# Gate folded into the output weights, row scaling moved into a ternary stage of one block

## The diff under test

The gate of the attention output is multiplied into the output weights of each pair on GpSimd, ahead of their split into a high and a low part; `yacc` then needs only the scaling by `rms`. One operation per tile on VectorE scales and adds the saved row (`scale_rows`): four tiles at the end of the decay layer, the other twelve in the first group of the ternary stage. The residual additions of GpSimd go. The product for the ternary sums moves behind eight projections of pair 4. The ternary stage becomes one block over all four groups with counting semaphores; the last group's four tiles get a bank each, and are finished and stored one by one.

```
@@ class Ahead
+    def saved_rows(self, v_all, t):
+        half = TILES // 2
+        if t < half:
+            return self.raw[:].rearrange("p k (a n) -> p (k a) n", n=D)[:, t, :]
+        return v_all[:, t - half, :]
+    def scale_rows(self, v_all, x, t):
+        return self.nc.vector.scalar_tensor_tensor(x[:, t, :], x[:, t, :], self.rms[:, 1, t:t + 1],
+                                                   self.saved_rows(v_all, t), ALU.mult, ALU.add)
@@ decay_layer, sync
-                sp.wait_ge(sem["o"], count(PAIRS, 0, 0))
+                sp.wait_ge(sem["sc"], count(PAIRS, 0, 0))
+                sp.wait_ge(sem["qd"], count(PAIRS, 0, 0))
                 sp.wait_ge(sem["saved"], 16)
-                sp.dma_start(v[:, TILES // 2:, :], x_dram[:, TILES // 2:, :]).then_inc(sem["saved"], 16)
+                sp.dma_start(feed.v_all[:, 0:TILES // 2, :], x_dram[:, TILES // 2:, :]).then_inc(sem["saved"], 16)
@@ decay_layer, scalar
-                    a.wait_ge(sem["wo"], 16 * (pr + 1))
+                    a.wait_ge(sem["wog"], pr + 1)
                     nc.scalar.copy(wo[0][:], wo_raw[:]).then_inc(sem["woh"], 1)
@@ decay_layer, tensor
                         pe.wait_ge(sem["wlqk"], pr)
+                        for item in wide("k", 0) + wide("q", 0):
+                            project(pr, item)
                         if pr == ROUND_FROM:
                             pe.wait_ge(sem["tsum"], 1)
                             pe.wait_ge(sem["yadd"], SHARES * (pr - 1))
                             nc.tensor.matmul(share_bank(0)[:, 0:3], tslice[:, 0:P], tsum[:], start=True, stop=True)\
                                 .then_inc(sem["tall"], 1)
-                        for item in wide("k", 0) + wide("q", 0):
-                            project(pr, item)
@@ decay_layer, gpsimd
                     outs(pr, 0)
+                    gp.wait_ge(sem["wo"], 16 * (pr + 1))
+                    nc.gpsimd.tensor_tensor(wo_raw[:], wo_raw[:], gates[:, 1, 0:1, :].to_broadcast([P, 2, D]),
+                                            ALU.mult).then_inc(sem["wog"], 1)
                     decay_queries(pr, 1)
...
-                for m in range(2, 4):
-                    add_saved(m)
                 gp.wait_ge(sem["lhigh"], 2)
                 nc.gpsimd.tensor_tensor(hT[1][:, 1, cols(0)], h_last[:, 1, :], hT[0][:, 1, cols(0)].bitcast(F32),
                                         ALU.subtract)
-                for m in range(4, SHARES):
-                    add_saved(m)
@@ decay_layer, vector
-                finish(0)
+                add_share(LAST, 0)
+                add_share(LAST, 1)
+                invert(0)
                 ve.wait_ge(sem["saved"], 16)
-                ve.wait_ge(sem["fin"], GT)
-                for m in range(2):
-                    at = slice(2 * m, 2 * m + 2)
-                    chain.did(nc.vector.tensor_tensor(x[:, at, :], yacc[:, at, :], saved_rows(m), ALU.add))
+                ve.wait_ge(sem["rr"], 1)
+                ve.wait_ge(sem["yadd"], SHARES * LAST + 2)
+                for t in range(GT):
+                    chain.did(ahead.scale_rows(feed.v_all, x, t))
...
-                finish(1)
+                add_share(LAST, 2)
+                add_share(LAST, 3)
...
-                finish(2)
+                add_share(LAST, 4)
+                add_share(LAST, 5)
+                for q in range(1, GROUPS):
+                    invert(q)
+                add_share(LAST, 6)
                 ve.wait_ge(sem["lhigh"], 1)
                 nc.vector.tensor_tensor(hT[1][:, 0, cols(0)], h_last[:, 0, :], hT[0][:, 0, cols(0)].bitcast(F32),
                                         ALU.subtract)
-                finish(3)
+                add_share(LAST, 7)
@@ ternary_ffn
-        turn(0, first=True)
-        with nc.Fori(1, GROUPS - 1) as g:
-            turn(g)
-        turn(GROUPS - 1, last=True)
+        LAST_ROUNDS = [(0, range(KE - 1)), (1, range(KE - 1)), (0, (KE - 1,)), (1, (KE - 1,)), (2, range(KE)),
+                       (3, range(KE))]
+        def down_bank(g, t):
+            if g < LAST:
+                return bank[6 + t // 2][:, (t % 2) * D:(t % 2 + 1) * D]
+            return (bank[6], bank[7], bank[0], bank[1])[t][:, 0:D]
...
+        with nc.Block() as block:
...
+                for g in range(GROUPS):
+                    norm.nth = g + 1
                     for e in range(KE):
...
+                        if e in (1, 3) and g:
+                            finish(g - 1, e // 2)
+                        if g == 0 and e != 5:
+                            some = {0: (4, 5), 1: (6, 7), 2: (8, 9), 3: (10, 11), 4: (), 6: (12, 13), 7: (14, 15)}[e]
+                            for t in some:
+                                chain.did(ahead.scale_rows(feed.v_all, x, t))
...
+                for t in range(GT):
+                    finish_tile(t)
```

More of the change, by code:

```diff
@@ L1468, in __init__ @@
         self.std = sb("std", [P, 2, GT])
+        self.rms = sb("rms", [P, 2, TILES])
         self.ident, self.eps, self.hT = ident, eps, hT
@@ L1583, in decay_layer @@
         ones = sb("ones", [P, 1])
-        rms = sb("rms", [P, 2, TILES])
+        rms = ahead.rms
         reps = sb("reps", [P, 1])
@@ L1594, in decay_layer @@
                     "raw", "wo", "small", "dec", "decm", "vec", "proj", "evac", "ktr", "ktok", "qd", "dl", "st", "sc",
-                    "sm", "o", "oT", "sq", "ssum", "g", "og", "ogh", "ogl", "y", "yadd", "saved", "ss", "rt", "rr", "fin", "xfin",
+                    "sm", "o", "oT", "sq", "ssum", "g", "og", "ogh", "ogl", "y", "yadd", "saved", "ss", "rt", "rr", "wog",
                     "whqk", "whv", "whg", "wlqk", "wlv", "wlg", "woh", "wol", "tin", "tabs", "tsum", "tall", "tlow",
@@ L2125, in scale_weights @@
                     nc.vector.memset(tsum[:], 0.0).then_inc(sem["tall"], 1)
[L2127 to L2131, removed]
                 mask_decays(0)
@@ L2172, in _, with invert @@
                                                 ALU.subtract).then_inc(sem["wlg"], 1)
-                def finish(q):
-                    add_share(LAST, 2 * q)
-                    add_share(LAST, 2 * q + 1)
+                def invert(q):
                     ve.wait_ge(sem["rt"], q + 1)
                     nc.vector.reciprocal(rms[:, 1, tiles(q)], rms[:, 0, tiles(q)]).then_inc(sem["rr"], 1)
-                    ve.wait_ge(sem["rr"], q + 1)
-                    scale_share(2 * q)
-                    scale_share(2 * q + 1)
-                finish(0)
+                add_share(LAST, 0)
+                add_share(LAST, 1)
+                invert(0)
                 ve.wait_ge(sem["saved"], 16)
-                ve.wait_ge(sem["fin"], GT)
-                for m in range(2):
-                    at = slice(2 * m, 2 * m + 2)
-                    chain.did(nc.vector.tensor_tensor(x[:, at, :], yacc[:, at, :], saved_rows(m), ALU.add))
+                ve.wait_ge(sem["rr"], 1)
+                ve.wait_ge(sem["yadd"], SHARES * LAST + 2)
+                for t in range(GT):
+                    chain.did(ahead.scale_rows(feed.v_all, x, t))
                 chain.settle()
@@ L2207, in _, with ternary_ffn @@
                                         ALU.subtract)
-                finish(3)
+                add_share(LAST, 7)
         sem.clear()
-def ternary_ffn(nc, bank, x, ahead, hT, tern_dram, ident, eps, mods, gates, out):
+def ternary_ffn(nc, bank, x, feed, ahead, hT, tern_dram, ident, eps, mods, gates, out):
     with ExitStack() as c:
@@ L2227, in ternary_ffn @@
         sem = Stage(nc, c, "tf", *LN_SEMS, "up", "gate", "silu",
-                    "hid", "hidh", "hidl", "store", "xdone")
+                    "hid", "hidh", "hidl", "store", "xdone", "lo", "down")
         wu, wg = ahead.w
         wd = down
-        rows = lambda g: x[:, bass.ds(g * GT, GT), :]
-        parts = lambda g: [part[:, :, bass.ds(g * GN, GN)] for part in hT]
-        factor, shift = mods[:, 1, 1, 1, :], mods[:, 1, 1, 0, :]
[L2235 to L2255, removed]
-                    high, low_ = parts(g)
-                    if first:
-                        pe.wait_ge(ahead.sem["tern0"], 16)
-                        pe.wait_ge(ahead.sem["tern1"], 16)
-                    for e in range(KE):
[L2261 to L2270, removed]
-                        pe.wait_ge(ahead.sem["tern2"], 16)
[L2272 to L2281, removed]
@@ new lines, in ternary_ffn @@
+        rows = lambda g: x[:, g * GT:(g + 1) * GT, :]
+        parts = lambda g: [part[:, :, g * GN:(g + 1) * GN] for part in hT]
+        LAST = GROUPS - 1
+        ROUNDS = [(0, range(KE - 1)), (2, range(KE - 1)), (0, (KE - 1,)), (2, (KE - 1,)), (1, range(KE)), (3, range(KE))]
+        LAST_ROUNDS = [(0, range(KE - 1)), (1, range(KE - 1)), (0, (KE - 1,)), (1, (KE - 1,)), (2, range(KE)),
[4 more added lines that the diff above has]
+            return (bank[6], bank[7], bank[0], bank[1])[t][:, 0:D]
@@ new lines, in ternary_ffn, with _, lift, grow @@
```

(147 more changed lines are left out.)

6 lines of the change are left out of this document (removed).

## The program it belongs to

```
# decaying attention, x is 2048 x 256, 16 heads of 128
out = scan over blocks(silu(x @ Wqkv.T))          # 2048 x 2048
rms = rsqrt(mean(out * out, axis=-1) + eps)       # one number per row
attn = (sigmoid(x @ Wg.T) * (out * rms * norm_w)) @ Wo.T
x = x + ga * attn                                 # ga: one number per column of x
h = layernorm(x) * (1 + cb) + sb
# ternary feed-forward, 1024 hidden
scale = mean(abs(W)) + 1e-8
W_q   = clip(round(W / scale), -1, 1) * scale     # for W_up, W_gate, W_down
x = x + gb * ((silu(h @ up_q.T) * (h @ gate_q.T)) @ down_q.T)
```

## Where the time went without the edit

| what | value |
|---|---|
| time, median of 3 | 1492.17 us (1489.43 to 1493.49) |
| profiled execution | 1492.07 us, span 1490.3 us |
| PE (TensorE) busy | 1388.5 us, 93% |
| DVE (VectorE) busy | 942.9 us, 63% |
| ACT (ScalarE) busy | 749.6 us, 50% |
| POOL (GpSimd) busy | 428.8 us, 29% |
| scaling of four tiles on DVE, first and second run (L2130) | 2.62 and 2.70 us, at 1355.84 and 1362.99 |
| the same, last run | 4.53 us, at 1373.41 |
| first ternary matmul (L2265) | at 1380.58 |
| last ternary matmul (L2287) | starts at 1482.75, takes 0.28 us |

### Profiler output for the unedited kernel

The page is one execution under the profiler, slowest core; times in us unless marked ns, Lnnn a source line. Parts: engine busy times, 40 slices in busy tenths (PEclk is TensorE's granted clock), DMA queues, the critical chain, the costliest instruction groups (busy, mean ns, idle before and its releaser), DMA issues. The chain is left out here.

```text
span 1490.3 us, 27190 instructions
## 1 busy us (share of the span) xinstructions
PE 1388.5 (93%) x10502; PEld 1046.1 (70%) x10502; DVE 942.9 (63%) x1567; ACT 749.6 (50%) x1449; POOL 428.8 (29%) x378
## 2 busy tenths in 40 slices
PE   3789999999999989789999999989999999997897
PEld 1456444444444545468999999979899998997786
DVE  5789988988998558634545353543746656458353
ACT  1123578878788832445535445443454535243553
POOL 3100001002000120214605354341534516244342
PEclk8899999999999999889999999999999999998999
DMA  4144101102000010020100101010111201102000
GB/s 178 57 164 144 42 2 36 53 2 66 23 2 2 3 60 1 1 92 1 40 6 20 41 16 51 15 50 1 32 61 29 64 15 37 40 1 85 30 28 29
DMA packets 32115, 60.36 MB, mean 41 GB/s; under 512 B 6260, under 2 KB 16245, under 8 KB 29941
## 3 DMA queue, kind: packets, MB, share of 16 engines
q1 hardware_dynamic: 31988, 58.64, 11.9%
HBM read 42.63 MB, written 15.73 MB: 39 GB/s over the span
## 5 line engine op out<-in xcount | busy, mean ns | idle before, releaser
L962 DVE TENSOR_REDUCE ra_pm<-psum 128x2 f32<-128x1024 f32 (+3 forms) x320 | 324.9, 1060 | 46.9 <-PE psum L1043 24.7
L1019 ACT ACTIVATE ra_prob<-psum 128x512 f32<-128x512 f32 (+3 forms) x640 | 298.3, 538 | 94.2 <-PE psum L1073 88.7
L96 PE MATMUL psum<-h1h,ahead_wh 128*128 128x512 f32 x384 | 161.8, 421 | 4.8 <-PEq L72 4.8
L1091 PE MATMUL psum<-ra_prob,vg 128*32 128x256 f32 (+2 forms) x2176 | 163.7, 389 | 0.5 <-POOL ra_prob L942 0.5
L1043 PE MATMUL psum<-kst,qst 48*128 48x512 f32 (+3 forms) x882 | 153.5, 403 | 4.2 <-DVE ra_pm L962 3.0
L98 PE MATMUL psum<-h1h,ahead_wl 128*128 128x512 f32 x384 | 152.7, 398 | 0.0
L97 PE MATMUL psum<-h1l,ahead_wh 128*128 128x512 f32 x384 | 152.0, 396 | 0.0
L1073 PE MATMUL psum<-qst,kst 50*128 50x512 f32 (+3 forms) x640 | 128.4, 420 | 4.1 <-ACT ra_prob L1019 1.7
L1043 PEld LDWEIGHTS psum<-kst,qst 48*128 48x128 f32 x882 | 76.1, 185 | 74.8 <-DVE ra_pm L962 35.8
L2105 DVE TENSOR_TENSOR x<-x,psum 128x512 f32<-128x512 f32 x56 | 38.1, 685 | 140.5 <-PE psum L98 140.5
L1998 POOL TENSOR_TENSOR da_ssum<-da_ssum,fe_upd 128x512 f32<-128x512 f32 x64 | 84.3, 1317 | 125.5 <-ACT fe_upd L1751 125.5
(11 more groups left out here) (246 smaller groups left out, 3106.4 us busy)
## 6 DMA issues: line engine op xcount, KB each, us to landing
qk_parts<-part SPq DMA_DIRECT2D x16, 512.0 KB, 4.8
ahead_raw<-in_wpair SPq DMA_DIRECT2D x8, 1024.0 KB, 5.9
kst<-qk_parts SPq DMA_DIRECT2D x96, 64.0 KB, 2.3
qst<-qk_parts SPq DMA_DIRECT2D x96, 64.0 KB, 2.3
mod_wm<-in_wmod SPq DMA_DIRECT2D x2, 1536.0 KB, 7.6
ternary<-da_tout SPq DMA_DIRECT2D x24, 128.0 KB, 2.0
fe_wo<-in_wo SPq DMA_DIRECT2D x9, 256.0 KB, 3.0
x<-in_x SPq DMA_DIRECT2D x1, 2048.0 KB, 13.5
```

What stands on the lines that cost most here:

```text
L96: nc.tensor.matmul(out, a[0], b[0], start=start, stop=False)
L962: nc.vector.tensor_reduce(pm[:, s % 2, t, 2 * pr:2 * pr + 2, p], bank.whole[:, banks[0]:banks[0] + 2, 0:w], AX.X, ALU.max).then_inc(sem["r ...
L1019: nc.scalar.activation(prob[:, b % NB, h, off:GN], bank[entry[-1][h % 2]][:, off:GN], ACT.Exp, scale=float(DK) ** -0.5).then_inc(sem["exp" ...
L1091: last = nc.tensor.matmul(AV[h * VW:(h + 1) * VW, on], vg[:, gi % 2, kb, h, :], prob[:, b % NB, h, on], start=(kb == 0), stop=(kb == GT * ...
```

## Measured

New time over old: 0.987, so faster.

The kernel after takes 1473.16 us (median of 4 runs, 1466.43 to 1479.27), the kernel before 1492.83 us over the same comparison; the ratio is 0.987, with a 95% interval of 0.9834 to 0.9907. That is 1.3% faster, with the interval clear of 1, 3 us short of the forecast of 1470 us and within its range of 1463 to 1477 us.

What follows compares the result with a forecast made beforehand. The prediction took TensorE to bound this part of the kernel and summed 7 (ternary sum) + 9 (handover) + 3.7 (block starts) + 2.9 (end) - 0.5 (added work) = 22 us, giving 1470 us, range 1463 to 1477.

Steps and rivals of the forecast that it cites:

- The handover to the ternary stage: Between the last half-row subtraction and the ternary stage: additions and last scalings leave, 6.1 us of a 9 us term.
- The shorter chain on VectorE ahead of the last LayerNorm: Two VectorE scalings (2.62 and 2.70 us) go there, shortening TensorE's 3.0 us wait for VectorE's addition; counted as 2 us.
- The clock behind the handover: Behind the handover to the ternary stage: the granted clock of 0.57 may recover in part, 1 us.
- Block starts and the end: Ternary stage: the other three block starts' waits go, 3.7 us; one tile left instead of four at the end, 2.9 us.
- The ternary sum: Start of pair 4: the 4.0 us stall and about 3 us from the 0.50 clock behind it all come back, 7 us.
- Slack on GpSimd: Eight gate products added on GpSimd, said to have slack there; with twelve row scalings they may cost 0.5 us.
- The slower outcome named there: ScalarE, waiting for gated output weights, holds up each pair's second head: 32 us outweigh the gain, 1502 us; slower 0.02.
- Scalings in the first ternary group: Twelve VectorE row scalings, 0.4 to 0.7 us each beside a product every 1.8 us; with gate products may cost 0.5 us.

## Looking back

### Why the prediction was right, and where a step missed

It said 1470 us, and 1473.16 us were measured (ratio 0.987, 0.9834 to 0.9907). The main cause of the gain is that TensorE, busy for 93% of the span before, lost waits: at the starts of the ternary stage's blocks 12.0 us became 2.2, a stall of 4.0 us ahead of the sum for the ternary scales went, with the lower clock behind it, and 3.0 us of waiting for VectorE's additions became 1.6. In the two profiles, from the first key transpose of the decay layer to the end, 832.7 us became 815.0; a second profile of the same kernel gave 812.0. That the forecast came within 3 us is in part luck: the interval of the ratio is 11 us wide, a cost put at nothing turned out to be 0.4 to 3.6 us, and other terms missed the other way.

- **The handover to the ternary stage: right.** GpSimd's residual additions and VectorE's last scalings were the only work left when the output matmuls were done, and taking them away was forecast at 6.1 us. The time from the last output matmul to the first ternary one fell from 8.6 to 2.4 us. With the twelve scalings put back to the end of the decay layer, it was 7.3 us again. With the gate folded and the scalings moved, and nothing else, the kernel took 0.9961 of before (0.9932 to 0.9989). The shorter chain on VectorE ahead of the last LayerNorm, counted as 2 us, is seen in TensorE's waits: 1.4 us less for VectorE's addition (3.0 before, 1.6 after), and the 0.5 us for the last normalized rows gone.
- **The clock behind the handover: smaller than counted.** One microsecond was counted for it. The gap is 2.2 instead of 8.3 us, and over the first 12 us of the ternary stage the granted clock was 0.86 instead of 0.81, an estimate of 0.6 us. With the stage in one block put alone into the kernel before, and the gap still at 8.3 us, that clock was 0.85 and the stage as short as after.
- **Block starts and the end: right, at 3.7 and 2.9 us.** With the stage in one block put alone into the kernel before, the ternary matmuls took 97.7 us instead of 102.5, and the end 4.3 instead of 7.3 us; that kernel ran at 0.994 of before (0.9909 to 0.9971). The stage gave 4.8 us, 1.1 more than the three waits that the profile names; about 0.5 of that is the clock by the same estimate, and no run splits up the rest.
- **The ternary sum: mis-sized.** All of 7 us were to come back by putting eight projections ahead of the product that spreads the sums. The 4.0 us stall and the half clock behind it did go: that stretch ran at 1.00, and of eight profiles the lower clock stands there in the three that have the stall and in none of the five without it. But with the sum moved alone the decay layer is 4.6 us shorter, and the whole 4.0 (828.7 for 832.7; ratio 0.995, 0.9915 to 0.9985). At the first output share of pair 4 about 6 us are saved (it starts 348.5 instead of 354.5 us after the first key transpose): TensorE waits 0.8 us there for VectorE to take the scales out of the same bank, since two tiny operations take 0.64 and 1.32 us instead of 0.17 and 0.16 while GpSimd is at work beside them. About 1.5 us more are lost around two further waits of TensorE for masked scores (VectorE applies the decays to them) in the later pairs, of which one also stands in a profile of an unchanged decay layer.
- **Slack on GpSimd: missed, a cost put at nothing.** The eight gate products were called free because GpSimd has slack. The slower outcome named there, ScalarE held up in every pair by the gated weights, did not come: ScalarE did not idle once ahead of its eight casts of these weights. But the products cost time in the pairs of heads. With the sum moved, the pairs took 668.3 and 668.5 us in two kernels without the product, and 668.9, 670.4 and 671.8 us in three profiles with it; with the sum in its old place 672.9 and 673.4 without and 676.5 with it. One way is through VectorE: a rounding that starts 0.22 us behind the product takes 1.39 us instead of 0.48, and TensorE waited 1.1 us for turned keys (transposed on TensorE, then taken out of their bank by VectorE) in one profile of after, 0.3 in the other, and never without the product. How much it costs differs by profile, and so does which engine starts first, since VectorE's rounding starts when its slice of weights lands.
- **Scalings in the first ternary group: right.** They were put at 0.5 us at most; the stage took 97.8 us with them and 97.7 without.

The Trainium skill, "SBUF — State Buffer", section "Who interferes with whom", says of operations on VectorE and GpSimd that both need the shared port: "Issue order, not op shape, decides who blocks." The trace agrees: with GpSimd's gate product ahead VectorE's rounding took 1.39 instead of 0.48 us, and with the rounding ahead the product took 1.47 instead of 1.32 us.

What stays open: why the clock falls at different places ahead of the decay layer and at the last output shares, and why the same product costs 0.4 us in one profile and 3.6 in another. No run here tells that apart.

### What to carry to other kernels

At a handover between two stages, look for the work that still runs when the bounding engine has finished, and ask whether the next stage needs it now: here one fused operation per tile, put beside the next stage's matmuls, was worth 5.6 us, and cost that stage nothing that can be measured. A stall on TensorE costs more than its idle time when the clock falls behind it (here 4.0 us of stall, and the six microseconds behind it at 0.50), but moving its cause also moves whatever must come after it, so follow the next user of the same bank before booking the whole stall. And where an experiment's effect is as small as the difference between two profiles of one kernel, profile the unchanged kernel again before the edit is given the credit, and compare stretches that end ahead of the places where the clock differs: here two kernels, with and without the gate product, came out at 709.9 and 709.4 us for the decay layer, and only the pairs of heads showed the product's cost.

### What was not expected of the hardware

- Operations of VectorE on 128x3 numbers, 0.16 us alone, took 0.64 and 1.32 us beside operations of GpSimd of 1.3 us each, and both ended within 0.03 us of the end of one of these: the wait had the other operation's length, not their own.
- Two profiles of one kernel differ by 3.0 us in 815 us of the same instructions: 1.4 us in the pairs of heads, where VectorE and GpSimd come together at different moments, and 1.6 us at the last output shares, where the granted clock was 0.83 over 10 us in one and 1.00 in the other.
- With the same instructions, the part ahead of the decay layer took 654.0 to 669.6 us, at a mean granted clock of 0.96 in the shortest and 0.93 in the longest. In the profile with the ternary stage in one block alone the clock from 300 to 340 us was at 0.62; in the second profile of after it stayed at 1.00. The columns are those of the stretches above:

```profile
300.00:340.00 40.00, 39.30 (x294) 17.55 (x292) 24.60 (x29) 20.75 (x43) 2.34 (x7) 0.62 0.01 2
```

```profile
300.00:340.00 40.00, 39.02 (x430) 18.46 (x430) 34.93 (x39) 31.01 (x63) 2.71 (x7) 1.00 0.01 3
```

TensorE did 294 matmuls in the first and 430 in the second, both 98% busy by the records: a busy share does not tell at which clock the work was done.
